# All loads on SyncE's queue in the order of use, the gate and up weights in one request each

## The diff under test

ScalarE issues no loads any more. SyncE issues gate, token tile 0, up, token tiles 1 to 3 and then the others as before. Gate and up come in one request each: partition p holds rows p, p + 117 and p + 234, each a run of 128 floats (512 B), where it held rows 3p to 3p + 2 as one run of 1,536 B. 118 partitions times 3 make 354 rows for 352, so rows 117 and 234 are loaded and quantised twice, and the transposes write them twice to the same place. The transposes land in row order, and ScalarE copies 352 columns straight through.

```diff
@@ -16,7 +16,8 @@
     FC = -(-FF // P)
     FP, LAST = FC * P, FF - (FC - 1) * P
 
-    WP = -(-FF // FC)
+    STEP_ROWS = FF // FC
+    WP = FF - (FC - 1) * STEP_ROWS
     HD, G = 8, 4
     H = w_o.shape[0] // HD
     J = H // G
@@ -264,11 +265,10 @@
                    lambda n: behind(WBIG_BANK[n], FP, WB)[0:(WP, WP, P)[n]], lambda n: weight(wscale, n, WB),
                    lambda n: weight(winv, n, WB), lambda n: weight(wscale, n, WB), lambda n: weight(wq, n, FP))
 
-        last_rows = lambda buf, n: cols(buf, n, FP)[WP - 1:WP].rearrange("p (c k) -> p c k", c=FC)
-        last_row = lambda w: w[FF - 1:FF, :].unsqueeze(1).to_broadcast([1, FC, P])
-
-        by_chunk = lambda ap, n: ap if n == 2 else ap.rearrange("k (c p) -> k p c", p=P)[:, 0:WP, :]
-        by_row = lambda ap, n: ap if n == 2 else ap[:, 0:FC * WP].rearrange("k (p c) -> k p c", c=FC)
+        three_rows = lambda w: bass.AP(w.tensor, w.offset, [[P, WP], [STEP_ROWS * P, FC], [1, P]])
+        rows_of = lambda buf, n: cols(buf, n, FP)[0:WP].rearrange("p (c k) -> p c k", c=FC)
+
+        w_cols = (FF, FF, FP)
         qx = Quant((s_xc, s_xmax, s_xscale, s_xinv, s_xdiv, s_xmag, s_xsum, s_xcode, s_xrs, s_xdeq),
                    lambda u: bank(XC_BANK[u], D), lambda u: cols(xa, u % NT, D), lambda u: bank(XBIG_BANK[u], D),
                    lambda u: cols(xt, u % NT, D), lambda u: behind(XBIG_BANK[u], D, XB), lambda u: cols(xscale, u, XB),
@@ -283,10 +283,10 @@
 
         @block.sync
         def _(sp):
-            whole = FC * (WP - 1)
             xv, xd = x_in.rearrange("(t p) d -> p t d", p=P), x[:, :].rearrange("p (t d) -> p t d", d=D)
-            sp.dma_start(wraw[0:WP - 1, 0:FP], w_gate[0:whole, :].rearrange("(p c) k -> p (c k)", c=FC)).then_inc(l_gate, 16)
-            sp.dma_start(last_rows(wraw, 0), last_row(w_gate)).then_inc(l_gate, 16)
+            sp.dma_start(rows_of(wraw, 0), three_rows(w_gate)).then_inc(l_gate, 16)
+            sp.dma_start(x[:, 0:D], x_in[0:P, :]).then_inc(l_x0, 16)
+            sp.dma_start(rows_of(wraw, 1), three_rows(w_up)).then_inc(l_up, 16)
             sp.dma_start(xd[:, 1:NT, :], xv[:, 1:NT, :]).then_inc(l_xrest, 16)
             sp.dma_start(wraw[:, 2 * FP:2 * FP + FF], w_down).then_inc(l_down, 16)
             sp.dma_start(wqkv_sb[:, :], w_qkv).then_inc(l_wqkv, 16)
@@ -406,13 +406,6 @@
 
         @block.scalar
         def _(act):
-            def load_weights():
-                whole = FC * (WP - 1)
-                act.dma_start(last_rows(wraw, 1), last_row(w_up)).then_inc(l_up, 16)
-                act.dma_start(x[:, 0:D], x_in[0:P, :]).then_inc(l_x0, 16)
-                act.dma_start(wraw[0:WP - 1, FP:2 * FP],
-                              w_up[0:whole, :].rearrange("(p c) k -> p (c k)", c=FC)).then_inc(l_up, 16)
-
             def load_table(n, function):
                 if n == 0:
                     act.wait_ge(half_made, 1)
@@ -424,7 +417,7 @@
 
             def evac_w(n):
                 act.wait_ge(*s_wT.done(n))
-                act.activation(by_row(cols(wT, n, FP), n), by_chunk(bank(W_BANK[n], FP), n), ACT.Copy,
+                act.activation(cols(wT, n, FP)[:, 0:w_cols[n]], bank(W_BANK[n], w_cols[n]), ACT.Copy,
                                scale=0.5 if n == 2 else 1.0).then_inc(s_wTe.of(n), 1)
 
             def evac(signal, of, n, dst, src):
@@ -507,7 +500,7 @@
                 act.activation(probs[:, at:at + PAIR * J * P], psum[:, first:first + PAIR * 512], ACT.Exp,
                                scale=ATT_SCALE).then_inc(s_exp.of(n), 1)
 
-            load_weights(); load_table(0, ACT.Silu); evac_x0(0); square_x(0); magnify(qw, 0); magnify(qx, 0)
+            load_table(0, ACT.Silu); evac_x0(0); square_x(0); magnify(qw, 0); magnify(qx, 0)
             evac_x0(1); evac_x0(2); evac_x0(3); magnify(qw, 1); square_x(1); evac_w(0); square_x(2); evac_x(0)
             magnify(qx, 1); magnify(qw, 2); magnify(qx, 2); square_x(3); evac_w(1); silu(0); evac_x(1)
             magnify(qx, 3); silu(1); evac_x(2); silu(2); magnify(qh, 0); evac_x(3); evac_wqkv(); magnify(qh, 1)
@@ -539,7 +532,7 @@
 
             def block_max(q, n, *emptied):
                 if q is qw:
-                    dve.wait_ge((l_gate, l_up, l_down)[n], (32, 32, 16)[n])
+                    dve.wait_ge((l_gate, l_up, l_down)[n], 16)
                     if n == 2:
                         dve.wait_ge(w_padded, 1)
                 else:
@@ -778,11 +771,12 @@
                     pe.matmul(bank(place, P), ident[:, :], ident[:, :], start=True, stop=True)
 
             def transpose_w(n, *emptied):
-                rows = (WP, WP, P)[n]
+                rows, step = ((WP, STEP_ROWS), (WP, STEP_ROWS), (P, P))[n]
                 pe.wait_ge(*s_wdeq.done(n))
                 free(emptied)
                 for c in range(FC):
-                    ins = pe.transpose(bank(W_BANK[n])[:, c * P:c * P + rows], cols(wq, n * FC + c, P)[0:rows],
+
+                    ins = pe.transpose(bank(W_BANK[n])[:, c * step:c * step + rows], cols(wq, n * FC + c, P)[0:rows],
                                        ident[0:rows, 0:rows])
                 ins.then_inc(s_wT.of(n), 1)
 
```

## The computation

```python
def fp4_linear(x, w):                       # x (512, 128) per core, gate and up w (352, 128), down w (128, 352)
    xq = fp4_quant_dequant(x)               # blocks of 16 along the last dim: scale = max|x| / 6, snap to the FP4 grid
    wq = fp4_quant_dequant(w)
    return einsum('bsk,nk->bsn', xq, wq)

def ffn(x):
    return fp4_linear(silu(fp4_linear(x, w_gate)) * fp4_linear(x, w_up), w_down)

x = x + 0.5 * ffn(layernorm(x))
x = x + attention(layernorm(x), w_qkv, w_o)  # 16 heads of 8, 4 key groups, causal, normed q and k, rope
x = x + 0.5 * ffn(layernorm(x))              # the same FFN weights again
```

## The kernel as it stood

| what | us |
|---|---|
| time, median of 3 runs (lowest to highest) | 77.09 (76.52 to 77.64) |
| time of the profiled execution | 77.48 |
| its span (first to last instruction) on the slowest core | 75.8 |
| spans of the 8 cores | 74.1 to 75.8 |
| busy in that span: TensorE, VectorE, ScalarE, GpSimd | 65.2, 55.8, 52.4, 43.2 |
| token tile 0: from issue to landing | 4.2 |
| token tiles 1 to 3: from issue to landing | 4.4 |
| down weights: from issue to landing | 5.6 |

### Profiler output for the unedited kernel

The page is one execution under the profiler, slowest core; times in us unless marked ns, Lnnn a source line. Parts: engine busy times, 40 slices in busy tenths (PEclk is TensorE's granted clock), DMA queues, the critical chain, the costliest instruction groups (busy, mean ns, idle before and its releaser), DMA issues.

```text
span 75.8 us, 1426 instructions; the slowest of 8 cores (74.1 to 75.8 us)
## 1 busy us (share of the span) xinstructions
PE 65.2 (86%) x401; PEld 41.6 (55%) x401; DVE 55.8 (74%) x220; ACT 52.4 (69%) x131; POOL 43.2 (57%) x93
## 2 busy tenths in 40 slices
PE   0906997899899899879997999999999998599970
PEld 0905986555467669335453273256223576499960
DVE  0330799989999999999867457576437999999820
ACT  0341467854683899999999997999799347566330
POOL 5540279888749966649488950493244047674700
PEclk9999999999999999999999999999999999999999
DMA  0497100000000000000000000000000000000021
GB/s 5 114 172 202 36 0 0 0 0 0 4 4 0 13 0 0 0 0 0 0 0 0 0 0 0 13 0 0 0 0 0 0 9 0 0 0 0 29 75 35
DMA packets 1975, 1.35 MB, mean 18 GB/s; under 512 B 320, under 2 KB 1968, under 8 KB 1968
## 3 DMA queue, kind: packets, MB, share of 16 engines
q1 hardware_dynamic: 1688, 1.02, 5.4%
q10 hardware_dynamic: 280, 0.25, 1.8%
HBM read 1.00 MB, written 0.26 MB: 17 GB/s over the span
## 4 chain that ended last, share of the span: by engine, by line
PE 47%; DVE 17%; issue 15%; POOL 14%; ACT 3%; POOLq 0%; DVEq 0%
PE psum L936 13%; PE psum L924 6%; PE psum L878 5%; PE psum L841 4%; POOL wq L329 3%; PE psum L850 3%; PE psum L832 3%; POOL rstd L336 3%; POOL xq L329 2%; PE psum L944 2%; DVE psum L548 2%; DVE h L626 2%; POOL wa L323 2%; PE psum L818 2%; PE psum L824 1%
## 5 line engine op out<-in xcount | busy, mean ns | idle before, releaser
L507 ACT ACTIVATE probs<-psum 128x1024 f32<-128x1024 f32 x20 | 19.4, 1031 | 0.6 <-PE psum L924 0.6
L778 PE MATMUL psum<-ident 128*128 128x128 f32 x46 | 9.5, 346 | 1.9 <-POOL ident L309 1.9
L336 POOL TENSOR_TENSOR rstd<-vareps,half 128x1 f32<-128x1 f32 x8 | 4.4, 549 | 11.3 <-ACT square L464 11.3
L936 PE MATMUL psum<-probs,v_sb 128*32 128x512 f32 x80 | 10.2, 601 | 0.5 <-DVE o_tok L726 0.4
L778 PEld LDWEIGHTS psum<-ident 128*128 128x128 f32 x46 | 8.4, 256 | 2.4 <-POOL ident L309 1.9
L323 POOL TENSOR_TENSOR ha<-h,hinv 128x352 f32<-128x352 f32 (+2 forms) x10 | 6.6, 667 | 4.7 <-DVE hinv L558 4.5
L391 POOL TENSOR_SCALAR_AFFINE_SELECT probs<-probs 128x1024 f32<-128x1024 f32 x6 | 6.5, 1092 | 1.4 <-ACT probs L507 1.4
L832 PE MATMUL psum<-wT,xT 128*128 128x352 f32 (+2 forms) x20 | 6.8, 430 | 0.5 <-ACT xT L432 0.4
L924 PE MATMUL psum<-qT,kT 32*128 32x512 f32 x40 | 6.5, 493 | 0.7 <-DVE kT L585 0.7
L474 ACT ACTIVATE sg<-psum 128x352 f32<-128x352 f32 (+2 forms) x10 | 3.9, 402 | 3.9 <-PE psum L832 3.9
L329 POOL TENSOR_TENSOR hq<-ht,hscale 128x352 f32<-128x352 f32 (+2 forms) x8 | 5.0, 636 | 2.2 <-DVE ht L574 2.2
(11 more groups left out here) (130 smaller groups left out, 165.7 us busy)
## 6 DMA issues: line engine op xcount, KB each, us to landing
out<-x_out SPq DMA_DIRECT2D x4, 64.0 KB, 1.6
x<-x_in SPq DMA_DIRECT2D x1, 192.0 KB, 4.4
wraw<-in_L_ffn_w_down SPq DMA_DIRECT2D x1, 176.0 KB, 5.6
wraw<-in_L_ffn_w_gate SPq DMA_DIRECT2D x1, 175.5 KB
wraw<-in_L_ffn_w_up ACTq DMA_DIRECT2D x1, 175.5 KB
wqkv_sb<-in_L_attn_w_qkv SPq DMA_DIRECT2D x1, 96.0 KB, 5.3
x<-x_in ACTq DMA_DIRECT2D x1, 64.0 KB, 4.2
wo_sb<-in_L_attn_w_o SPq DMA_DIRECT2D x1, 64.0 KB, 4.8
```

The lines of the kernel that those rows point to most:

```text
L336: pool.tensor_tensor(rstd[:, u:u + 1], vareps[:, u:u + 1], half[:, 0:1], ALU.pow).then_inc(s_rstd.of(u), 1)
L507: act.activation(probs[:, at:at + PAIR * J * P], psum[:, first:first + PAIR * 512], ACT.Exp, scale=ATT_SCALE).then_inc(s_exp.of(n), 1)
L778: pe.matmul(bank(place, P), ident[:, :], ident[:, :], start=True, stop=True)
L936: ins = pe.matmul(bank(PV_BANK[t])[g * ROWS:(g + 1) * ROWS, :], cols(v_sb, kt * G + g, ROWS), group_probs(m, g), start=m == FIRST_STEP[t], ...
```

## Forecast, written ahead of the run

The prediction took the kernel's start to be bound by the wait for token tile 0: 77.1 - 2.1 = 75.0 us, plus 0.1 for gain lost in fixed orders, gives 75.1 us, 8 times in 10 between 74.2 and 76.4.

## Measured

| | before | after |
|---|---|---|
| time, median (lowest to highest) | 77.03 us (76.52 to 77.64) | 84.38 us (83.74 to 84.64) |
| time of the profiled execution | 77.48 | 84.64 |
| its span on the slowest core | 75.8 | 82.9 |
| spans of the 8 cores | 74.1 to 75.8 | 79.9 to 82.9 |

What follows compares the result with a forecast made beforehand.

Steps and rivals of the forecast that it cites:

- the price of gate's transfer: At the start: gate's 177 KB in 512 B runs take about 1.1 us instead of 0.55, landing near 3.9.
- the predicted landings: Loads at the start: gate lands near 3.9 us, tile 0 near 4.3, up near 5.4.
- The price of short runs: Gate and up loads: 512 B packets move at 160 GB/s, against 319 in a stretch with longer rows.
- The bad case: Requests of SyncE's queue share DMA engines; tile 0 lands about 6.5, up past 7; 77.8 us; slower by over 2% 0.07.
- What was said of the other loads: Up lands near 5.4, before its maximum at 6.6 us; the other loads end about when they did.
- the start reaches the end nearly whole: After the start, the quantiser is a closely packed ladder over all engines; 0.1 us allowed for gain lost in fixed orders.
- Copying 352 straight columns instead of 354 permuted ones: The copy of the transposed weights, now 352 straight columns: priced at nothing.
- The gain of the order: At the start: tile 0, issued behind gate at about 1.2 us, lands near 4.3 instead of 6.37, 2.1 us earlier.
- tile 0's wait: At the start: TensorE can transpose tile 0 only at 6.37 us, released by its DMA, though gate is there at 3.33.

## Looking back

### Why the prediction was wrong

The prediction said 75.1 us, between 74.2 and 76.4, and gave a slowdown of over 2% a chance of 0.07; the kernel took 84.38.

**The step that failed** was the price of gate's transfer: 177 KB in runs of 512 B at 160 GB/s take 1.1 us, 0.55 more than before, so gate lands near 3.9 us and tile 0 near 4.3. Gate was there at 7.89, 4.56 us later than before, and tile 0 at 8.26. The rate was taken from other transfers, on the idea that the length of a run sets it. Here the number of DMA engines sets it. With 118 partitions a request ran on about two of sixteen (share 0.15, 44 GB/s); with the same order, queue and run length, 120 partitions gave 76.15 us, 124 gave 78.24 and 128 gave 76.1. This is the main cause of the outcome: 118 has no divisor up to 16 above 2. Gate and up land 4.1 and 6.2 us later than with 120 partitions, and the kernel is 8.2 us slower than with 120. In the Trainium skill this is the rule of "DMA: Bandwidth & Descriptors", section "Why a DMA increments its semaphore by 16 and not by 1"; by it 117, the partitions of the kernel before, gives 13 engines. The trace of before agrees: gate moved at 240 GB/s there, with a share of 0.76 between 2.0 and 2.5 us (13 / 16 = 0.81):

```profile
...
2.00:2.50 0.50, 0.50 (x3) 0.50 (x4) 0.15 (x1) 0.00 (x0) 0.50 (x7) 1.00 0.76 240
...
```

Its count of packets under 512 B agrees too. The 128 rows of the rope table and 16 from each of its 14 requests would be 352; the two requests on 117 partitions fall 3 short each, and the two for the last row, whose slowest dimension is its three copies, 13 each: 352 - 6 - 26 = 320, as the page of before has it (packets under 512 B 320).

**Tile 0 had to wait for gate all the same.** The prediction had tile 0 land 0.4 us behind gate, and so it did (8.26 behind 7.89), but with gate 4 us late. Of the sixteen engines that carried tile 0, fourteen were done by 5.5 us; the last two shares ended only with gate, by 7.7 us.

**With enough engines the predicted landings come out.** With 120 partitions the eight cores took up gate at 3.51 to 3.83 us (3.9 predicted) and tile 0 at 3.74 to 4.79 (4.3 predicted). Up came later than predicted (near 5.4): VectorE took it up at 6.04 to 7.12 us, and on the slowest core it waited for the load until 6.71.

**The price of short runs was wrong even in itself.** With 128 partitions runs of 512 B moved at 339 GB/s in the best half microsecond. The 160 GB/s came from a stretch in which two queues and several kinds of transfer were in flight, and was read as if run length explained it.

**The bad case was there with a wrong mechanism and size.** The prediction's own case for a slowdown had the requests of one queue share the engines, and 77.8 us, a figure it gives no working for. One queue is harmless: with all loads on SyncE's queue in the new order, but gate and up in their old shape, the kernel took 76.04 us. What did happen in the queue is that an issue behind a request on few engines is held: 3.08 us for tile 0, which took 0.39 before, and 4.52 us for tiles 1 to 3. With gate and up on 118 partitions, but tile 0 and up on ScalarE's queue again, the kernel was slower still, 85.69 us.

**What was said of the other loads missed** for the same reason. The prediction had up land before VectorE wants it and the others end about when they did: up's maximum came at 12.92 instead of 8.70, tiles 1 to 3 at 13.46 instead of 9.93.

**That the start reaches the end nearly whole held**, with the other sign. The first exponential of the attention moved on the slowest core from 34.00 to 41.16 us, by 7.16, and the rest took 41.8 and 41.7 us, before and after.

**The clock was not foreseen.** Of the 7.16 us, about 4.2 are the late loads alone: on the slowest core before, up's maximum stands at 8.70 and the first exponential at 34.00; on a core after that ran at full speed they stand at 12.65 and 38.21, both about 4 us later. The slowest core after had its tiles only 0.24 us later than that one (13.46 against 13.22), but the first exponential 2.95 us later. Between 13 and 25 us its granted clock was 0.57, near the lower level of 1.2 GHz, and the gate matmul of tile 0 took 1.54 us there and 0.86 at full clock. A third core (core 3) had its tiles later still, at 13.76, ran at full speed and had its first exponential at 38.82. By this comparison of cores the half clock costs about 2.7 us of the slowest core's loss. TensorE had stood idle for 4.3 and 1.7 us before it, waiting for loads; but the third core had stood idle for 4.42 and 1.63 us and kept its speed. That the late loads bring the half clock is therefore argued, not shown. More filling products of the identity in TensorE's waits did not take it away (84.4 us), as 2.22 us of the second wait stayed open.

**Copying 352 straight columns instead of 354 permuted ones costs and gains nothing**, as predicted: 0.46 and 0.47 us.

**The gain of the order was sized too large.** The prediction took 2.1 us, because it read tile 0's wait off the slowest core, 6.37 us; over the eight cores of before tile 0 was taken up between 4.49 and 6.37, 5.33 in the mean, and with 120 partitions at 4.26 in the mean. On three of the eight cores of before up's maximum already waited for up's own load (0.34 to 0.66 us). Once tile 0 was early, the maximum of up became what is waited for (0.34 to 0.77 us on the slowest cores with 120 and 128 partitions). With 120 partitions the slowest core also ran at half clock from 13 to 15 us. The order alone, and the order with enough engines, gave 1.2 to 1.6%, about 1 us.

### What to carry to other kernels

Before changing the shape of a load, count the partitions of its request and find their largest divisor up to 16: with 16 or 15 (128, 120 partitions) the loads moved at over 300 GB/s in their best half microsecond here, with 4 (124) at 58 to 76 GB/s in the stretches shown, and with 2 (118) at 40 to 44. Packing two requests into one is a loss if it moves the count from 117 to 118; overlapping rows a little more (rows p, p + 112, p + 224 on 128 partitions) gives the same single request on all engines. Read such a transfer off the DMA share of its own stretch, not off the rate of other transfers, and a wait off all the cores.

### What the runs showed of the hardware

- A request on few DMA engines also holds the queue's issues behind it: 3.08 us behind 118 partitions (0.41 behind 120), 4.52 us for the next pair, and with 124 partitions 2.19 us for the fourth request. Why the issue is held is not shown, only its duration.
- Two queues don't add engines. Gate and up of 118 partitions, one on each queue, kept a share of 0.15 and 38 GB/s together. One engine moved about 20 GB/s: 40 / 2 with 118 partitions, 339 / 16 = 21 with 128, and 58 / 4 to 76 / 4 = 15 to 19 with 124.
- A request that runs on all engines is still held up by one that runs on two of them: of tile 0's sixteen shares fourteen were done by 5.5 us and the last two came with the end of gate, by 7.7 us.
- The granted clock of the records alone does not tell how fast TensorE runs. The same gate matmul took 0.86 us on three cores and 1.54 us on five, and three of those five have a recorded clock of 1.00 throughout. Products of the identity took 205 ns for each of their two matmuls after a wait of 4.3 us and 121 ns after TensorE had been kept busy, at a granted clock of 1.00 in both.
